# Routed attention of a two-layer kernel: products of the weights of each head in place of query, key, value and head stages

### What does this kernel compute?

```python
# x: layernorm of the running x, (b, n=128, d=128); g=4 groups, H=8 heads, DH=64
q_top, q_idx = jax.lax.top_k(einsum('bnd,gd->bgn', x, w_qr), 128)   # gate of every token
kv_top, kv_idx = jax.lax.top_k(einsum('bnd,gd->bgn', x, w_kvr), 64) # the 64 kept tokens
q = einsum('bgnd,ged->bgne', x[bidx, q_idx], w_q)
k, v = split(einsum('bgnd,ged->bgne', x[bidx, kv_idx], w_kv), 2, axis=-1)
v = v * sigmoid(kv_top)
# one null key and null value is put before the 64 of each head
attn = softmax(einsum('bghid,bghjd->bghij', q, k) * DH ** -0.5)
o = einsum('bghij,bghjd->bghid', attn, v)
o = einsum('bgne,gde->bgnd', heads_side_by_side(o), w_out) * sigmoid(q_top)
# summed over the groups at each token, divided by the count, times tanh(gate), added to x
```

### What does the change do?

Both weight matrices on the query and key side are multiplied once for each head in the prologue, and so are those on the value and output side. A step then applies the first product to the 64 kept tokens (`f4_keys`), which gives for each head a 128 x 64 matrix that meets the normed tokens directly in the scores, one f32 matmul of 512 columns a group. It applies the second product to the kept tokens (`f4_values`), 512 columns in place of 256 for each group, and the weights of the softmax times that result is summed over the heads straight into the projected output (`f8`). The query stage (f16, 16 x 3 matmuls, with four evictions on ACT) and the head stage `f7` (16 f32 matmuls, with four evictions on ACT) are gone. Keys take 32 x 3 matmuls of 64 columns in place of 16 x 3. Keys, values and scores of a group use the same bank one after the other. `f8` of sequence i-1 moves to the place after `f2`, in front of `x4`, on both PE and VectorE. The prologue has 20 turns in place of 16, of which 16 are matmuls of two weights, scale factors for two products, and one more maximum over a weight; the first four evictions leave VectorE. The diff, cut to its core:

```diff
--- before.py
+++ after.py
...
-TURNS = 4 * G
+PROD_EXP = TOP_EXP - 6
+TURNS = 5 * G
 F6_ORDER = (1, 0, 3, 2)
-V_BANK = (7, 7, 4, 4)
-Q_BANK = (7, 5, 6, 4)
...
-        wqT = sb("wqT", [P, 2, GP, P], F16)
-        wkT = sb("wkT", [P, 2, GP, P], F16)
-        wvT = sb("wvT", [P, 2, G, GH * DH], F16)
+        wqk = sb("wqk", [P, 2, G * GH, P], F16)
+        wvo = sb("wvo", [P, 2, G * GH, P], F16)
...
-            return (wqT, wkT, wvT4)[n // G][:, part, 4 * (n % G):4 * (n % G) + 4, :]
+            product, m = (wqk, n - G) if n < 3 * G else (wvo, n - 3 * G)
+            return product[:, part, 4 * m:4 * m + 4, :]
+
+        def prep_col(n):
+            return slice(0, 1) if n < 3 * G else slice(1, 2)
+
+        def f_bank(g):
+            return bank[4 + (1 + g) % 4]
...
-                nc.scalar.copy(xT2, bank[6][:, 0:S])
-                nc.scalar.copy(xT2_parts[:, 0, :], bank[6][:, 0:S]).then_inc(r["r_xT"].sem, 1)
+                nc.scalar.copy(xT2, bank[6][:, 0:S]).then_inc(r["r_xT"].sem, 1)
...
-                for g in range(G):
-                    act.wait_ge(r["r_q_ps"].sem, r["r_q_ps"](b, g + 1))
-                    nc.scalar.activation(qT2[:, 4 * g:4 * g + 4, :],
-                                         bank[Q_BANK[g]][:, :].rearrange("p (c s) -> p c s", c=4),
-                                         ACT.Copy, scale=q_scale[:, 0:1]).then_inc(r["r_q"].sem, 1)
...
             def f4(b):
                 act.wait_ge(r["r_kvs"].sem, r["r_kvs"](b, 1))
                 for g in range(G):
-                    act.wait_ge(r["r_v_ps"].sem, r["r_v_ps"](b, g // 2 + 1))
-                    src = bank[V_BANK[g]][:, (g % 2) * 4 * DH:(g % 2 + 1) * 4 * DH].rearrange("p (c e) -> p c e", c=4)
-                    for h2, half in enumerate((TOP, LOW)):
-                        ins = nc.scalar.activation(vd2[half, 4 * g:4 * g + 4, h2 * DH:(h2 + 1) * DH], src[half, :, :],
-                                                   ACT.Copy, scale=kvs[half, g:g + 1])
-                    ins.then_inc(r["r_v"].sem, 1)
+                    act.wait_ge(r["r_vo_ps"].sem, r["r_vo_ps"](b, g + 1))
+                    nc.scalar.activation(vo[:, 4 * g:4 * g + 4, :], f_bank(g)[:, :].rearrange("p (c d) -> p c d", c=4),
+                                         ACT.Copy, scale=kvs[:, g:g + 1]).then_inc(r["r_vo"].sem, 1)
...
-            def f7(b):
-                for n, g in enumerate(F6_ORDER):
-                    act.wait_ge(r["r_o_ps"].sem, r["r_o_ps"](b, n + 1))
-                    nc.scalar.copy(oT2[:, 4 * g:4 * g + 4, :],
-                                   bank[4 + (1 + g) % 4][:, :].rearrange("p (c s) -> p c s", c=4)).then_inc(r["r_oT"].sem, 1)
...
+            kept(0, 1, 2, 3)
             act.wait_ge(scales_up.sem, 1)
-            kept(0, 1, 2, 3, 4, 5), x2(0), kept(6, 7)
+            kept(4, 5), x2(0), kept(6, 7)
             act.wait_ge(zeros.sem, 7)
-            x3(0), kept(8, 9, 10, 11), x4(0, 0, 4), kept(12, 13, 14, 15), x5(0), x6(0)
+            x3(0), kept(8, 9, 10, 11), x4(0, 0, 4), kept(12, 13, 14, 15), x5(0), kept(16, 17, 18, 19), x6(0)
...
-            def f4(b, n):
-                dve.wait_ge(r["r_k_ps"].sem, r["r_k_ps"](b, n + 1))
-                src = bank[5 + n][:, :].rearrange("p (c j) -> p c j", j=NK)
-                for h2, half in enumerate((TOP, LOW)):
-                    ins = nc.vector.tensor_scalar(kd2[half, 8 * n:8 * n + 8, h2 * NK:(h2 + 1) * NK], src[half, :, :],
-                                                  k_scale[half, 0:1], None, ALU.mult)
-                ins.then_inc(r["r_k"].sem, 1)
+            def f4(b, g):
+                dve.wait_ge(r["r_xw_ps"].sem, r["r_xw_ps"](b, g + 1))
+                nc.vector.tensor_scalar(xw[:, GH * g:GH * (g + 1), :], f_bank(g)[:, :].rearrange("p (h j) -> p h j", j=NK),
+                                        y_scale[:, 0:1], None, ALU.mult).then_inc(r["r_xw"].sem, 1)
...
             def step(i, far=True, near=True, last=2):
                 f2(i)
+                if last:
+                    f8(i - 1, last == 1)
                 if near:
                     x4(i + 1, 0, 2)
                 f3_low(i)
                 if near:
                     x4(i + 1, 2, 4)
                 f3(i)
+                f4(i, 0)
                 if near:
                     x4b(i + 1, 0, 1)
-                f4(i, 0)
+                f4(i, 1)
                 if near:
                     x4b(i + 1, 1, 2)
-                f4(i, 1)
+                f4(i, 2), f4(i, 3)
...
+                    if G <= n < 2 * G:
+                        pe.wait_ge(prep_ev_act.sem, n - G + 1)
+                    if n >= 2 * G:
+                        pe.wait_ge(prep_ev.sem, 4 + n - 2 * G + 1)
+                    for c in range(4):
+                        to = bank[4 + n % 4][:, c * P:(c + 1) * P]
+                        if n < G:
+                            ins = tr(to, wo_nat[:, n, c * P:(c + 1) * P], ident[:, :])
+                            continue
+                        g, half = (n - G) // 2 % G, (TOP, LOW)[n % 2]
+                        if n < 3 * G:
+                            ins = mm(to, wkv_nat[half, 8 * g + c, :], wq_nat[half, 4 * g + c, :], start=True, stop=True)
+                        else:
+                            ins = mm(to, wkv_nat[half, 8 * g + 4 + c, :], woT[half, 4 * g + c, :], start=True, stop=True)
                     ins.then_inc(prep_ps.sem, 1)
 
...
             def f2(b, first=False):
                 pe.wait_ge(r["r_xT"].sem, r["r_xT"](b, 1))
-                if not first:
-                    pe.wait_ge(r["r_oT"].sem, r["r_oT"](b - 1, 4))
                 for g in range(G):
                     ins = mm(bank[6][:, g * S:(g + 1) * S], wkr[:, g, :], xT2, start=True, stop=True)
                 ins.then_inc(r["r_L_ps"].sem, 1)
+                if not first:
+                    pe.wait_ge(r["r_PT"].sem, r["r_PT"](b - 1, 3))
                 mm(bank[4][:, 0:G + G * GH], xT2, wsm[:, :], start=True, stop=True).then_inc(r["r_lg_ps"].sem, 1)
-                pe.wait_ge(r["r_xT_lo"].sem, r["r_xT_lo"](b, 1))
-                for g in range(G):
-                    if g == 2:
-                        pe.wait_ge(r["r_L"].sem, r["r_L"](b, 1))
-                    if g == 3:
-                        pe.wait_ge(r["r_lg"].sem, r["r_lg"](b, 1))
-                    for c in range(4):
-                        ins = mm_parts(bank[Q_BANK[g]][:, c * S:(c + 1) * S], (wqT[:, 0, 4 * g + c, :], wqT[:, 1, 4 * g + c, :]),
-                                       (xT2_parts[:, 0, :], xT2_parts[:, 1, :]))
-                    ins.then_inc(r["r_q_ps"].sem, 1)
 
...
-            def f4(b):
+            def f4_keys(b, first=False):
                 pe.wait_ge(r["r_xs_lo"].sem, r["r_xs_lo"](b, 1))
-                pe.wait_ge(r["r_q"].sem, r["r_q"](b, 4))
-                for n in range(2):
-                    for c in range(8 * n, 8 * n + 8):
-                        ins = mm_parts(bank[5 + n][:, (c % 8) * NK:(c % 8 + 1) * NK], (wkT[:, 0, c, :], wkT[:, 1, c, :]),
-                                       (xsel2[:, 0, c // 4, 0:NK], xsel2[:, 1, c // 4, 0:NK]))
-                    ins.then_inc(r["r_k_ps"].sem, 1)
                 for g in range(G):
-                    if g == 2:
+                    if g == 0 and not first:
+                        pe.wait_ge(r["r_y"].sem, r["r_y"](b - 1, 1))
+                    if g == 1:
+                        pe.wait_ge(r["r_L"].sem, r["r_L"](b, 1))
+                    if g == 3:
                         pe.wait_ge(r["r_kvs"].sem, r["r_kvs"](b, 1))
-                    at = (g % 2) * 4 * DH
-                    w = wvT[:, :, g, :].rearrange("p t (c h e) -> p t h c e", c=4, h=2)
+                    for h in range(GH):
+                        n = GH * g + 4 * (h % 2) + h // 2
+                        ins = mm_parts(f_bank(g)[:, h * NK:(h + 1) * NK], (wqk[:, 0, n, :], wqk[:, 1, n, :]),
+                                       (xsel2[:, 0, g, :], xsel2[:, 1, g, :]))
+                    ins.then_inc(r["r_xw_ps"].sem, 1)
+
+            def f4_values(b):
+                for g in range(G):
+                    pe.wait_ge(r["r_xw"].sem, r["r_xw"](b, g + 1))
                     for n, (tok, part) in enumerate(((0, 1), (0, 0), (1, 0))):
                         for h2, half in enumerate((TOP, LOW)):
-                            ins = mm(bank[V_BANK[g]][half, at:at + 4 * DH], xsel2[:, tok, g, :], w[:, part, h2],
+                            at = GH * g + 4 * h2
+                            ins = mm(f_bank(g)[half, :], xsel2[:, tok, g, :], wvo[:, part, at:at + 4, :],
                                      start=(n == 0), stop=(n == 2))
-                    if g % 2:
-                        ins.then_inc(r["r_v_ps"].sem, 1)
+                    ins.then_inc(r["r_vo_ps"].sem, 1)
 
             def f5(b, g0, g1):
                 for g in range(g0, g1):
-                    pe.wait_ge(r["r_k"].sem, r["r_k"](b, min(g + 1, 2)))
-                    if g >= 2:
```

(149 more changed lines are left out.)

19 lines of the change are left out of this document (6 added, 13 removed).

### Where does the old version spend its time?

One profiled execution on the slowest core, in us unless ns is written; L12 is line 12 of the kernel. 1 busy time (PEld: TensorE's weight loads), 2 busy tenths in 40 slices (PEclk: granted clock), 3 DMA queues, 4 the chain that ended last, 5 costly groups with the idle time before them and its releaser, 6 DMA issues.

```text
span 906.5 us, 19498 instructions
## 1 busy us (share of the span) xinstructions
PE 773.8 (85%) x6675; PEld 653.8 (72%) x6675; DVE 655.5 (72%) x1903; ACT 602.2 (66%) x2045; POOL 164.2 (18%) x190
## 2 busy tenths in 40 slices
PE   1866869887597898999999898999999998989787
PEld 1745669756385787778787787778787877777777
DVE  2757693682477787878787877878788877878643
ACT  2453106364187878788787878687887878687754
POOL 2031000101021212131221212131321212121301
PEclk9969899887699999999999999999999999999988
DMA  7400005000000000000000000000000000000000
GB/s 236 182 0 0 1 8 178 1 0 1 1 1 1 2 4 0 3 0 3 3 0 3 0 3 0 3 0 3 3 0 3 0 3 0 3 0 4 5 1 7
DMA packets 13585, 15.06 MB, mean 17 GB/s; under 512 B 2130, under 2 KB 10731, under 8 KB 13300
## 3 DMA queue, kind: packets, MB, share of 16 engines
q1 hardware_dynamic: 11024, 13.74, 4.7%
q10 hardware_dynamic: 2532, 0.95, 0.4%
HBM read 13.64 MB, written 1.05 MB: 16 GB/s over the span
## 4 chain that ended last, share of the span: by engine, by line
ACT 35%; DVE 29%; PE 17%; issue 15%; POOL 1%; ACTq 1%; DVEq 1%; DMA 1%; POOLq 0%
ACT merge_region L567 9%; ACT early_region L622 7%; ACT expert_region L613 6%; PE bank L1336 4%; ACT merge_region L575 3%; DVE late_region L941 3%; PE bank L1251 2%; ACT merge_region L556 2%; DVE merge_region L1012 2%; DVE merge_region L817 2%; DVE merge_region L1008 2%; DVE late_region L1086 2%; DVE merge_region L1003 2%; PE bank L1482 2%; ACT merge_region L581 1%
## 5 line engine op out<-in xcount | busy, mean ns | idle before, releaser
L395 POOL TENSOR_TENSOR merge_region<-merge_region,late_region 128x512 f32<-128x512 f32 x64 | 67.1, 1057 | 224.4 <-DVE late_region L976 224.4
L567 ACT ACTIVATE merge_region<-bank,late_region 128x128 f32<-128x128 f32 x256 | 89.8, 402 | 8.9 <-DVE late_region L970 8.9
L547 ACT ACTIVATE merge_region<-bank 128x512 f32<-128x512 f32 x64 | 38.3, 598 | 66.2 <-PE bank L1326 57.6
L622 ACT ACTIVATE early_region<-bank,late_region 128x64 f32<-128x64 f32 x256 | 77.4, 357 | 0.4
L613 ACT ACTIVATE expert_region<-bank,late_region 64x256 f32<-64x256 f32 x128 | 60.9, 476 | 6.5 <-PE bank L1436 4.5
L1482 PE MATMUL bank<-woT,expert_region 128*128 128x128 f32 x512 | 62.7, 283 | 2.3 <-DVE early_region L1064 2.3
L1447 PE MATMUL bank<-expert_region 128*128 128x128 f32 x512 | 63.3, 277 | 0.6 <-ACT expert_region L613 0.6
L622 ACT ACTIVATION_READ_ACCUMULATOR early_region<-bank,late_region 128x1 f32 x256 | 63.6, 249 | 0.0
L1482 PEld LDWEIGHTS bank<-woT,expert_region 128*128 128x128 f32 x512 | 61.3, 200 | 2.5 <-DVE early_region L1064 2.5
L1358 PE MATMUL bank<-merge_region 128*128 128x256 f32 x256 | 62.4, 387 | 0.0
L567 ACT ACTIVATION_READ_ACCUMULATOR merge_region<-bank,late_region 128x1 f32 x256 | 61.9, 242 | 0.0
(11 more groups left out here) (287 smaller groups left out, 2150.1 us busy)
## 6 DMA issues: line engine op xcount, KB each, us to landing
expert_region<-in_L_ffn_TW SPq DMA_DIRECT2D x2, 2048.0 KB, 10.1
x_all<-in_x SPq DMA_DIRECT2D x4, 256.0 KB, 7.1
early_region<-in_ctx SPq DMA_DIRECT2D x4, 256.0 KB, 7.9
expert_region<-in_L_ffn_w_out SPq DMA_DIRECT2D x1, 1024.0 KB, 14.7
out_x<-w1n SPq DMA_DIRECT2D x16, 64.0 KB, 1.5
wq<-in_L_xattn_Wq SPq DMA_DIRECT2D x1, 512.0 KB
wk<-in_L_xattn_Wk SPq DMA_DIRECT2D x1, 512.0 KB
wv<-in_L_xattn_Wv SPq DMA_DIRECT2D x1, 512.0 KB
```

Source lines behind the costliest of these rows:

```text
L395: nc.gpsimd.tensor_tensor(part, part, rinv[:, 4 * j:4 * j + 4].unsqueeze(2).to_broadcast([P, 4, S]), ALU.mult).then_inc(t["x_pn"].sem, 1)
L567: ins = nc.scalar.activation(Pm[:, 4 * j + h, :], bank[(2 + j) % 4][:, h * S:(h + 1) * S], ACT.Exp, bias=nmx[:, 4 * j + h:4 * j + h + 1], ...
L622: ins = nc.scalar.activation(P2[:, g, at], bank[4 + (1 + g) % 4][:, at], ACT.Exp, bias=nm2[:, g, h:h + 1], accum_out=den[:, g, h:h + 1])
```

### What were the times without the change?

| what | value |
|---|---|
| median of 3 runs | 911.88 us (905.12 to 913.49) |
| span of the profiled execution | 906.5 us |
| PE (matmul) busy | 773.8 us, 85% of the span |
| DVE (VectorE) busy | 655.5 us, 72% |
| ACT (ScalarE) busy | 602.2 us, 66% |
| POOL (GpSimd) busy | 164.2 us, 18% |
| chain that ended last, by engine | ACT 35%, DVE 29%, PE 17%, issue 15% |

### What happened to the run time?

The edit cost 3.9% of the run time.

The kernel after took 944.79 us (median of 4 runs, 944.33 to 948.59) against 908.89 us for the kernel before (median of 4). The ratio is 1.0389, with a 95% interval of 1.0353 to 1.0425: slower by 3.9%. The profiled execution has a span of 943.1 us against 906.5, that is 36.6 us more.

The account below looks back on a forecast made before the run. No engine alone but a chain through ACT, DVE's inverse roots and x3 on PE bounds a step; 912 + 17 (chain) + 26 (clock) + 3 (prologue) - 9 (tail) = 949 us, lowered to 942, range 900 to 962.

Parts of the forecast that it names:

- this mechanism: PE hole from the last softmax transposes to x3: the clock falls, about 1.8 us a step, 26 us in all, held likely.
- The hole in the prologue: Kernel before, 187.9 to 192.7: read as a PE hole after which four x3 value records took 3.08 us against 2.00.
- A chain bounds the step, and what was removed lay beside it: Whole step: no engine alone bounds it, a chain of some 41 us does; most removed work lies beside that chain.
- The stretch of ScalarE: ACT stretch: 3 us more PE in series, value evictions 3.94 to 2.5 us but waiting; 1.5 us more per step.
- The projection's new place: Projection moves from before x2 to the ranking gap: 0.5 us off the chain, 0.2 us added for eviction ahead of x4.
- Prologue and tail: Prologue 3 us more for an extra maximum and four turns; tail 9 us less, as stages stood in series there.
- the step down to 942: Forecast total: lowered from the sum of 949 us to 942, since the clock may fall only in part of the steps.

### Why was the prediction right?

**The main cause, measured.** The removed head stage (one 64-wide output per head, 3.74 us of PE a step) had run while VectorE computed the inverse roots of the ordinary attention. Without it PE stood still for 5.3 us a step, its granted clock fell from 1.00 to 0.50, that is from 2.4 to 1.2 GHz, and the value projection of the ordinary attention and the first transposes after the hole ran at the lower level: 3.78 us in place of 1.98 for the four value records. They stand on the chain of waits. The stretch from the value projection to the ranking of the tokens grew from 5.58 to 7.99 us a step, 2.4 of the 3.2 us that a step lost. With 16 useless matmuls (3.74 us, the time of the head stage) put into the hole, and nothing else touched, the stretch went back to 5.58 us and the kernel from 944.79 to 918.45 us, against 906.53 for the kernel before in the same series. The filling left 1.75 us of the hole open. Where that rest comes from was not taken apart; the projection, which had also run ahead of the hole, moved away as well.

The prediction named this mechanism and called it likely. It put the price at 1.8 us a step for a hole of 4.8 us, from the prologue of the kernel before, where the same four value records had taken 3.08 us after such a hole. The mechanism was right, and this term of the sum was too small by a quarter, 1.8 against 2.4. In the prologue the clock was still at 1.00 when the four records began, and fell 0.75 us into them (kernel before; stretch, length, busy time of the engines, then granted clock, DMA share, GB/s):

```profile
192.69:193.44 0.75, 0.75 (x2) 0.45 (x3) 0.75 (x2) 0.00 (x0) 0.00 (x0) 1.00 0.00 0
193.44:196.85 3.41, 3.41 (x10) 1.89 (x10) 2.31 (x4) 1.36 (x3) 0.00 (x0) 0.50 0.01 2
```

In the loop of the kernel after it had fallen within the hole, and all four records ran at the lower level:

```profile
423.83:428.62 4.79, 4.79 (x10) 2.61 (x11) 1.74 (x3) 1.29 (x3) 0.29 (x1) 0.50 0.00 0
428.62:431.80 3.18, 3.18 (x31) 3.18 (x30) 1.42 (x3) 2.96 (x7) 0.00 (x0) 1.00 0.00 0
```

At a granted clock of 0.50 half of this time is lost: 1.7 us of 3.41 in the prologue, and 2.4 of 4.79 in the loop. The hole in the prologue had been misread too. In the 4.8 us from 187.9 to 192.7 PE still ran eight transposes of weights, and it stood still for 3.97 us:

```profile
187.68 1.04 PE L1286 MATMUL bank<-ident,expert_region 128*128 128x128 f32 x8
192.69 3.08 PE L1336 MATMUL bank<-wv,merge_region 128*128 128x512 f32 x4 [3.97 <-DVE merge_region L955]
```

The Trainium skill, TensorE: Matmul & The Clock Gate, Part 1, names two states of the array's clock, 1.2 GHz when it has been idle and 2.4 GHz when it has been busy. The trace agrees, with windows at 0.50 and 1.00 and 1.91 times the duration for the same four records (3.78 against 1.98).

**A chain bounds the step, and what was removed lay beside it.** Right for the matmuls. In the kernel before with three quarters of the query and head matmuls left out, a step took 41.1 us wherever the clock held, as with all of them. PE's busy share of 85% did not set the time. ACT was busy 87 us less in the kernel after, and no stretch of the step became shorter by more than 0.25 us; no run removes these evictions alone.

**The stretch of ScalarE.** This is the stretch from the first exponential of a step to the sums of the routed softmax. Keys and values cost 2.7 us more of PE there (keys 1.56 to 2.96 us, values 1.50 to 2.78), in series before the scores; ScalarE saves 1.3 us on evictions (3.94 to 2.63 us) but waits for the values. The prediction put +1.5 us a step and it was +0.69: direction right, size less than half. In the kernel after ScalarE waits 1.2 us for the first value result and 0.7 us for the later transposes, together 1.9, where the kernel before had 0.1; less the 1.3 us saved, that leaves 0.5 of the 0.69. Lines of the kernel after in this stretch (busy, mean ns | idle before it, releaser):

```profile
L610 ACT ACTIVATE expert_region<-bank,late_region 128x512 f32<-128x512 f32 x4 | 2.6, 688 | 1.2 <-PE bank L1430 1.2
L580 ACT COPY merge_region<-bank 128x512 f32<-128x512 f32 x4 | 2.1, 590 | 0.7 <-PE bank L1364 0.7
```

The prediction also had the output of the ordinary attention wait behind the added work; ScalarE stood idle for only 0.1 us ahead of its eviction. That the added products do cost time is shown by cutting them to a third with the hole filled: the stretch went from 18.90 to 18.07 us.

**The projection's new place.** Predicted were -0.5 us for leaving its old place and +0.2 us for its eviction in the new one. The two stretches in which these places lie changed by -0.25 and +0.29 us; if that is the projection's doing, which no run shows by itself, the move brought nothing. Its PE time is 3.74 us and not the 3.51 that the prediction reads from a row that starts in the middle of it; the sum does not use the figure.

**Prologue and tail.** Predicted +3 and -9 us; measured +0.7 and -8.8. Why the four extra turns and the extra maximum cost so little, no run shows.

**The sum.** From a start of 912 us the terms gave 949 us, and the prediction was drawn down to 942 because the clock might fall in part of the steps only. It fell in all 14 steps of the loop: the stretch after the hole took 7.05 to 8.09 us, against 5.6 us in each of them in the kernel before. So the step down to 942 was wrong in its reason. That 942 lies within 3 us of 944.79 owes something to errors that cancel: the clock was put 0.6 us a step too low and ScalarE's stretch 0.8 us too high, and the start was 3 us above the 908.89 of all four runs. From start to end the prediction has 30 us more, and 35.9 were measured.

### What carries over to other kernels?

Before taking work off an engine, look at what that work fills. A stage on PE that runs while another engine holds the chain can be free (here a step took 41.1 us with a quarter of its matmuls as with all), and removing it can open a hole in which the clock falls to half; what follows the hole then pays, even if it was not touched. In such a kernel, plan the new order so that some real work stands in the hole (here the projection would be a candidate; that was not tried), or measure with a filling of useless matmuls what the clock costs: here 26 us of 945.

### What did the runs show of the hardware that was not expected?

After a much shorter hole the clock fell too, and not every time. With three quarters of the query and head matmuls of the kernel before left out, PE stood still for the same 2.15 us ahead of the same matmuls in 12 of the 14 steps of the loop. In five of them the clock was at its lower level for some or all of the four value records (2.55 to 3.78 us), in seven it was at full (1.98 us). It fell in the first six steps (in the first two the hole was 3.9 and 2.0 us), held in the next seven and fell in the last. The stretch after it took up to 8.6 us, longer than after the hole of 5.3 us (at most 8.1 us). The Trainium skill, TensorE: Matmul & The Clock Gate, Part 1, says of the rise to the full clock that its point varies, because it depends on where in time the first matmul lands. A fall that comes in some steps and not in others with the same code would fit that; these traces alone do not show what decides it.
